# One-hot times running sums: the lower half of every second product moved from VectorE to GpSimd

## The chip, the core and the metric

The kernel runs on one core of a Trainium2 chip. The metric is the device time of one execution in microseconds; a comparison is between medians of several executions.

## The reference, cut to what matters

The reference is a chain of four graph layers over 12500 nodes of 128 features and 200000 edges. Each layer normalises the nodes, gathers along the edges, sums into nodes and adds the result back:

```python
edge_index = jnp.stack([src, dst])
h = jnp.maximum(_layernorm(x, axis=-1), 0.0)
x = x + _L0_gnn_ref(h, edge_attr_128, ..., edge_index)   # sum of edge features per node, MLP
...
x = x + _L1_gnn_ref(h, edge_attr_128, src, dst, ...)      # attention over the edges
...
x = x + _L2_gnn_ref(h, edge_index, ...)                   # forward and backward sums over edges
...
x = x + _L3_gnn_ref(h, edge_index, edge_weight, ...)      # weighted mean, norm
```

None of that arithmetic is touched here. Edges arrive sorted by `dst`. The third layer also needs them grouped by `src`, and the kernel sorts them itself, on the chip: each edge gets a place in a second list. The change lies in the computation of these places.

## The kernel before

The program is a list of phases with a barrier after each: `p_const`, `p_lists`, `p_cells`, `p_rank`, `p_bases`, `p_perm`, and then the layers. Inside a phase every engine runs its own written-out list of instructions in order, and waits on semaphores where it needs another engine's work. The phase of the change is `p_rank` (lines 440 to 674). No transfer of any size runs in it.

The 200000 edges are cut into 121 chunks of 1664 edges, which lie as 13 columns of 128. For each edge, `p_rank` finds its rank among the edges of its chunk with regard to the group (`src` divided by 128, one of 98). Five chunks (`k5`) make a set; there are 25 sets, the last of one chunk. The work per chunk:

- `hot(c)` on VectorE (L536): one-hots of the groups, `OHA`, a 128x13x98 bf16 tile (1274 elements per partition), in a ring of ten buffers.
- TensorE (L652): 13 matmuls of the one-hots with ones (counts) and 13 with a lower triangle (running counts within a column).
- ScalarE (`groups`, L497 to L501, once a set) rounds the counts; `scan` on VectorE (L570, once a set) makes the offsets of the groups; `sums` (L579, once a set) adds offsets and running counts from PSUM into `SUM`.
- The sums need more digits than a bf16 has, so ScalarE (`upper`, L509) writes the upper piece as bf16 into `SP2[..][:, 0]` and VectorE (L595) the rest, the lower piece, into `SP2[..][:, 1]`; this last one raises `sp`.
- `pick(c)` on VectorE (L554): one instruction multiplies the one-hots with both pieces, 2 x 1274 products, into `TM[c % 2]`. There are two buffers of `TM`, so it waits for `pk` of chunk c-2.
- `adds(c)` on TensorE (L639): 14 matmuls with the identity gather the 98 groups of both halves of `TM` into 14 sums per column in PSUM, and raise `pk`.
- `picked(c)` on VectorE (L560): a reduction from PSUM to one number per edge, the rank.
- Beside that ScalarE makes sign tiles (L516) and VectorE (`low`, L544) one-hots of the node within its group, which TensorE multiplies with `OHA` (L660, L665) for node degrees.

The order on VectorE, per set q: the five `hot` of the next set, L595, and then per chunk `pick(c)`, `picked(c-1)`, `low(c+5)`, with `scan` behind the fourth and `sums` behind the fifth chunk. GpSimd does four short instructions at the head of the phase (L475 to L479) and then nothing.

Two other places serve as witnesses in the rows. In `p_l1_nodes` GpSimd multiplies a 128x512 tile with one value per row and block (L2325, `side`) while VectorE runs four `scalar_tensor_tensor` with an operand in PSUM (L2302) and four with both tile operands in SBUF (L2307). L1404 and L2608 to L2614 are GpSimd's other additions and subtractions of tiles: L1404 takes two f32 tiles, L2608 an f32 tile and one broadcast value with a bf16 result, L2610 an f32 and a bf16 tile.

Of the kernel before, what the change touches and what calls it, by code (L numbers as in the profile page):

```python
# [8 lines left out]
ALU = mybir.AluOpType  # L9
# [8 lines left out]
CT = 13  # L18
# [6 lines left out]
def gnn(nc, x, src, dst, ea, ew, u, W1, b1, W2, b2, w, w_r, att, loop_w, Ws, bs, Wd, bd_,  # L25
# [414 lines left out]
    def p_rank():  # L440
# [5 lines left out]
        p = Phase()  # L446
        n, k5 = NCK, 5
# [3 lines left out]
        LOB = WP  # L451
        GD, SX, DT_, SX2 = XR[:, 2450:2578], XR[:, 2578:2676], XR[:, 2676:2804], XR[:, 2804:2902]
        lo = p.sem("lo")
        pk = p.sem("pk")
        sg, sx, gd, dq, dc = (p.sem(k) for k in ("sg", "sx", "gd", "dq", "dc"))
        sgf = [p.sem(f"sgf{i}") for i in range(2)]
        W = 98 * k5
        OHA = [YT[:, 637 * i:637 * i + 637].bitcast(BF16).rearrange("p (t a) -> p t a", a=98) for i in range(2 * k5)]
        TM = [GF[:, 1274 * i:1274 * i + 1274].bitcast(BF16).rearrange("p (k t a) -> p k t a", k=2, a=98) for i in range(2)]
        MSK, LBI = XR[:, 0:W], XR[:, W:2 * W]  # L460
        SUM = XR[:, 2 * W:3 * W]
        SP2 = [XR[:, 3 * W + W * i:4 * W + W * i].bitcast(BF16).rearrange("p (k a) -> p k a", k=2) for i in range(2)]
# [4 lines left out]
        cq, sc_, su, hi, sp = (p.sem(k) for k in ("cq", "sc", "su", "hi", "sp"))  # L467
        LOWF = p.tile([128, 128])
        oh, tt, rk, sm, sl, dv, g, lb, st = (p.sem(k) for k in (
            "oh", "tt", "rk", "sm", "sl", "dv", "g", "lb", "st"))  # L470
        sets = [list(range(c, min(n, c + k5))) for c in range(0, n, k5)]

        @p.on("gpsimd")
        def _(e):
            e.memset(MSK, 1.0).then_inc(g, 1)  # L475
            e.memset(LOWF[:], 1.0).then_inc(g, 1)
            e.wait_ge(g, 2)
            e.memset(MSK.rearrange("p (c a) -> p c a", a=98)[:, :, 0], 0.0)
            e.affine_select(out=LOWF[:], in_=LOWF[:], compare_op=ALU.is_gt, fill=0.0, base=0,  # L479
                            pattern=[[1, 128]], channel_multiplier=-1).then_inc(g, 1)  # L480

        @p.on("sync")
        def _(e):
# [42 lines left out]
        @p.on("vector")  # L526
        def _(e):
            e.wait_ge(g, 3)
            e.tensor_copy(LOWB, LOWF[:]).then_inc(lb, 1)
            e.tensor_tensor(GD[:, 1:128], ID[:, 1:128], ID[:, 0:127], ALU.subtract)  # L530
            e.tensor_tensor(GD[:, 0:1], ID[:, 0:1], ID[:, 127:128], ALU.add).then_inc(gd, 1)
            def hot(c):
                if c >= 2 * k5:
                    e.wait_ge(sgf[1], c - 2 * k5 + 1)
                    e.wait_ge(sm, c - 2 * k5 + 1)
                e.tensor_tensor(OHA[c % (2 * k5)].rearrange("p t (a d) -> p t a d", d=2),  # L536
                                IOB[:, 0:98].rearrange("p (a d) -> p a d", d=2).unsqueeze(1).to_broadcast([128, CT, 49, 2]),
                                AWD[:, CT * c:CT * c + CT, :].unsqueeze(2).to_broadcast([128, CT, 49, 2]), ALU.is_equal
                                ).then_inc(oh, 1)

            def low(c):
                if c >= 2:
                    e.wait_ge(sgf[1], c - 1)
                e.tensor_tensor(LO[c % 2].rearrange("p t (a d) -> p t a d", d=2),  # L544
                                IOB[:].rearrange("p (a d) -> p a d", d=2).unsqueeze(1).to_broadcast([128, TL, 64, 2]),
                                WPD[:, CT * c + TS_:CT * c + CT, :].unsqueeze(2).to_broadcast([128, TL, 64, 2]), ALU.is_equal
                                ).then_inc(lo, 1)

            def pick(c, q):

                if c >= 2:
                    e.wait_ge(pk, c - 1)
                o = 98 * (c % k5)
                e.tensor_tensor(TM[c % 2], OHA[c % (2 * k5)].unsqueeze(1).to_broadcast([128, 2, CT, 98]),  # L554
                                SP2[q % 2][:, :, o:o + 98].unsqueeze(2).to_broadcast([128, 2, CT, 98]), ALU.mult
                                ).then_inc(sm, 1)

            def picked(c):
                e.wait_ge(pk, c + 1)
                e.tensor_reduce(LP[:, CT * c:CT * c + CT], PS[:, 6 + c % 2, 0:14 * CT].rearrange("p (t a) -> p t a", a=14),  # L560
                                AX, ALU.add).then_inc(sl, 1)

            def scan(q):

                m = 98 * len(sets[q])
                o = 1 if q == 0 else 0
                e.wait_ge(cq, 3 * q + 3)
                if q >= 2:
                    e.wait_ge(su, q - 1)
                e.tensor_tensor_scan(LBQ[q % 2][:, o:m], NGA[:, W * q + o - 1:W * q + m - 1], MSK[:, o:m], 0.0, ALU.add, ALU.mult  # L570
                                     ).then_inc(sc_, 1)

            def sums(q):
                m = 98 * len(sets[q])
                e.wait_ge(sc_, q + 1)
                e.wait_ge(rk, sets[q][-1] + 1)
                if q:
                    e.wait_ge(sp, q)
                e.scalar_tensor_tensor(out=SUM[:, 0:m], in0=LBQ[q % 2][:, 0:m], scalar=4.0, in1=PS[:, 2 + q % 2, 0:m],  # L579
                                       op0=ALU.mult, op1=ALU.add).then_inc(su, 1)  # L580
            e.memset(LBQ[0][:, 0:1], 0.0).then_inc(gd, 1)
            e.wait_ge(gd, 2)
            for c in sets[0]:
                hot(c)
            for c in sets[0]:
                low(c)
            scan(0)
            sums(0)
            for q in range(len(sets)):
                if q + 1 < len(sets):  # L590
                    for c in sets[q + 1]:
                        hot(c)
                m = 98 * len(sets[q])
                e.wait_ge(hi, q + 1)
                e.tensor_tensor(SP2[q % 2][:, 1, 0:m], SUM[:, 0:m], SP2[q % 2][:, 0, 0:m], ALU.subtract).then_inc(sp, 1)  # L595
                e.wait_ge(sp, q + 1)
                for c in sets[q]:
                    pick(c, q)
                    if c:
                        picked(c - 1)  # L600
                    if c + k5 < n:
                        low(c + k5)
                    if c == sets[q][3 % len(sets[q])] and q + 1 < len(sets):
                        scan(q + 1)
                if q + 1 < len(sets):
                    sums(q + 1)
            picked(n - 1)
            e.wait_ge(sl, n)
            link = chain(e, dv)
            k = NCK * CT  # L610

            av, wv = AWD[:, :, 0].rearrange("p (c t) -> p c t", t=CT), WP.rearrange("p (c t) -> p c t", t=CT)
            e.wait_ge(sg, n)
            e.wait_ge(sgf[1], n)
            link(e.memset(WP, 0.0))
            for d in range(1, CT):
                q = (XR, GF)[d % 2][:, 0:k].rearrange("p (c t) -> p c t", t=CT)[:, :, d:CT]
                link(e.tensor_tensor(q, av[:, :, d:CT], av[:, :, 0:CT - d], ALU.is_equal))
                link(e.tensor_tensor(wv[:, :, d:CT], wv[:, :, d:CT], q, ALU.add))
            PO, T1, T2 = (v.bitcast(I32) for v in (XR[:, 0:k], GF[:, 0:k], GF[:, k:2 * k]))  # L620
            link(e.tensor_tensor(LP, LP, WP, ALU.add))
            link(e.tensor_copy(PO, LP))
            link(e.tensor_scalar(T1, PO, 2, 127, ALU.arith_shift_right, ALU.bitwise_and))
            link(e.tensor_copy(WPD, T1.unsqueeze(2).to_broadcast([128, k, 2])))
            link(e.tensor_scalar(T2, PO, 9, None, ALU.arith_shift_right))
            link(e.tensor_scalar(T2, T2, 2, None, ALU.arith_shift_left))
            link(e.tensor_scalar(T1, PO, 3, None, ALU.bitwise_and))
            link(e.tensor_tensor(T1, T1, T2, ALU.add))
            link(e.tensor_copy(LPD, T1.unsqueeze(2).to_broadcast([128, k, 2])))

        @p.on("tensor")
        def _(e):
            def adds(c):
                e.wait_ge(sm, c + 1)
                if c >= 2:
                    e.wait_ge(sl, c - 1)
                for a in range(0, 98, 14):
                    for k in range(2):
                        i = e.matmul(PS[:, 6 + c % 2, 0:14 * CT].rearrange("p (t a) -> p t a", a=14), IDB[:],  # L639
                                     TM[c % 2][:, k, :, a:a + 14], start=(a + k == 0), stop=(a == 84 and k == 1))  # L640
                i.then_inc(pk, 1)
            e.wait_ge(lb, 1)
            for q, s in enumerate(sets):
# [3 lines left out]
                for c in s:  # L647
                    o = 98 * (c % k5)
# [19 lines left out]
            for c in range(max(0, sets[-1][-1] + 1 - k5), n):  # L668
                adds(c)
# [2251 lines left out]
```

## Time and profile before

| | us |
|---|---|
| median of 3 executions | 8263.04 (8261.57 to 8265.17) |
| profiled execution | 8272.11 |
| its span, first to last instruction | 8270.4 |
| the chunk loop of `p_rank` (start to end in the span) | 99.6 to 525.5 |
| mean granted clock of TensorE | 0.875 |

The page of the profile has the busy time of each engine over the whole span; stages have different limits, so the stretch of `p_rank` is read from views that were asked for that stretch alone. Of a group of instructions the views give the busy time, the mean duration of one and the idle time of the engine ahead of it with its releaser. VectorE's instructions overlap a little at their ends: what one costs in a row of them is the distance from its start to the next one's start.

### The profile page before, as it was taken

The page shows a single profiled execution, that of the slowest core. Times are in us where ns is not written, and L with a number is a line of the kernel's source. Part 1 is how long each engine was busy: PE and PEld are TensorE (multiplying, and loading weights), DVE is VectorE, ACT ScalarE, POOL GpSimd, SP SyncE. Part 2 cuts the span into 40 slices and gives each one's busy share as a digit, 9 for nine tenths or more (in the row PEclk, how much of TensorE's full clock was granted, in tenths as well). Part 3 has the DMA queues.
Part 4 walks back from the last instruction along what each step waited for, and adds up shares of the span by engine and source line. Part 5 has one row for each costly group of instructions (what it writes and reads, how often), then busy time and mean ns, then how long its engine had stood idle before and what let it go on. Part 6 is the DMA issues. An engine that isn't in the chain of part 4 may idle for free. (4 is left out here: it accounts for less than half of the span.)

```text
span 8270.4 us, 219356 instructions
## 1 busy us (share of the span) xinstructions
PE 6684.7 (81%) x59894; PEld 5664.1 (68%) x59895; DVE 6166.1 (75%) x20052; ACT 3276.2 (40%) x9071; POOL 4362.2 (53%) x5518
## 2 busy tenths in 40 slices
PE   5955577699788888888876988885988884997887
PEld 5855577666466666666675777774987774997775
DVE  7999888733477777777776777776877766887776
ACT  4743333344333333333333540003650005668995
POOL 0000366600277777777733557773657761566771
PEclk8975799899877777777788999998999995999996
DMA  0000466511244444444445877776887763887773
GB/s 24 2 2 1 107 152 152 128 37 37 58 106 107 106 106 106 106 106 106 106 129 190 287 261 208 208 201 172 338 311 207 208 188 120 336 338 216 208 208 115
DMA packets 640402, 1262.20 MB, mean 153 GB/s; under 512 B 121108, under 2 KB 179132, under 8 KB 639896
## 3 DMA queue, kind: packets, MB, share of 16 engines
q1 hardware_dynamic: 418919, 704.46, 25.8%
q0 software_dynamic: 199040, 544.46, 24.4%
q10 hardware_dynamic: 22196, 10.20, 0.4%
q8 instruction: 129, 2.11, 0.1%
q14 instruction: 118, 0.97, 0.0%
HBM read 780.96 MB, written 477.75 MB: 152 GB/s over the span
## 5 line engine op out<-in xcount | busy, mean ns | idle before, releaser
L1214 POOL DMA_INDIRECT GS<-t1d,KI x1564 | 1487.2, 951 | 547.8 <-issue 528.9
L1106 PE MATMUL PS<-w,GS 128*128 128x128 f32 x6128 | 794.7, 282 | 176.3 <-DVE AREA L1048 67.1
L1106 PE MATMUL PS<-w,AREA 128*128 128x128 f32 x6048 | 807.9, 283 | 155.4 <-DVE w L1005 62.5
L1106 PEld LDWEIGHTS PS<-w,GS 128*128 128x128 f32 x6128 | 727.1, 193 | 244.2 <-DVE w L1005 164.2
L1005 DVE TENSOR_TENSOR w<-PS,KI 128x512 f32<-128x512 f32 x964 | 666.5, 691 | 300.6 <-issue 281.1
L1106 PEld LDWEIGHTS PS<-w,AREA 128*128 128x128 f32 x6048 | 721.0, 191 | 242.3 <-DVE w L1005 137.7
L2549 PE MATMUL PS<-AREA 128*128 128x128 bf16 x13392 | 842.5, 220 | 6.4 <-ACT GS L2475 3.5
L2549 PEld LDWEIGHTS PS<-AREA 128*128 128x128 bf16 x13392 | 792.0, 98 | 76.8 <-issue 4.6
L2524 DVE TENSOR_SCALAR AREA<-PS,w 128x1024 bf16<-128x1024 bf16 x558 | 715.9, 1284 | 158.8 <-PE PS L2535 158.7
L2493 POOL TENSOR_TENSOR AREA<-AREA,w 128x192 int32<-128x192 int32 x1116 | 528.1, 504 | 471.6 <-PE PS L2549 293.9
L1665 ACT ACTIVATE w<-PS,w 128x48 f32<-128x48 f32 x1564 | 341.5, 301 | 916.1 <-PE PS L1660 916.1
L2475 ACT ACTIVATE GS<-PS 128x1024 f32<-128x1024 f32 x558 | 571.3, 1024 | 312.8 <-PE PS L2549 301.8
L1106 PE MATMUL PS<-w,XR 128*128 128x128 f32 x3128 | 489.3, 305 | 165.3 <-DVE w L1005 164.4
L1258 POOL DMA_INDIRECT keyd<-AREA x482 | 471.3, 978 | 260.6 <-issue 136.8
L1717 PE MATMUL PS<-w,XR 128*128 128x128 f32 x3128 | 587.1, 345 | 0.0
L1237 POOL DMA_INDIRECT GS<-xbuf,KI x484 | 463.1, 957 | 178.8 <-issue 106.0
L1106 PEld LDWEIGHTS PS<-w,XR 128*128 128x128 f32 x3128 | 416.2, 207 | 198.6 <-DVE w L1005 195.6
L1711 PE MATMUL PS<-w,GS 128*128 128x128 f32 x3128 | 540.2, 330 | 0.0
L1237 POOL DMA_INDIRECT AREA<-xbuf,KI x480 | 458.9, 956 | 146.2 <-issue 110.6
L1717 PEld LDWEIGHTS PS<-w,XR 128*128 128x128 f32 x3128 | 501.2, 244 | 48.9 <-issue 27.9
L1005 DVE TENSOR_TENSOR w<-PS,XR 128x512 f32<-128x512 f32 x558 | 385.9, 692 | 177.7 <-issue 170.9
L1711 PEld LDWEIGHTS PS<-w,GS 128*128 128x128 f32 x3128 | 511.9, 247 | 0.7
(431 smaller groups left out, 14138.4 us busy)
## 6 DMA issues: line engine op xcount, KB each, us to landing
xbuf<-GS SPq DMA_DIRECT2D x558, 512.0 KB
XR<-in_edge_attr SPq DMA_DIRECT2D x780, 256.0 KB
pbuf<-AREA SPq DMA_DIRECT2D x482, 256.0 KB
GS<-t1d,KI POOLq DMA_INDIRECT x1564
AREA<-t2d ACTq DMA_DIRECT2D x121, 64.0 KB
GS<-xbuf,KI POOLq DMA_INDIRECT x484
keyd<-AREA POOLq DMA_INDIRECT x482
AREA<-xbuf,KI POOLq DMA_INDIRECT x480
```

Of the source, the lines that this page charges most:

```text
L1005: return e.tensor_tensor(SEL[s % 3], num.unsqueeze(1).to_broadcast([128, 4, width]), kl.unsqueeze(2).to_broadcast([128, 4, width]), ALU.is ...
L1106: i = e.matmul(PS[:, s % 3, 0:128], feats(s)[0:m, r, 0:D], SELW[s % 3][0:m, width * r:width * r + 128], start=(r == 0), stop=(r == 3))
L1214: e.indirect_dma_start(GS[0:m, s, r, 0:wide], None, table, bass.IndirectOffsetOnAxis(ap=idx[0:m, c:c + 1].bitcast(U32), axis=0)).then_inc( ...
L1237: e.indirect_dma_start(gslot(s), None, buf, bass.IndirectOffsetOnAxis(ap=idx[:, b:b + 1].bitcast(U32), axis=0)).then_inc(ready[s], 16)
L1258: e.indirect_dma_start(keyd, bass.IndirectOffsetOnAxis(ap=SI[:, b:b + 1].bitcast(U32), axis=0), MP[:, 5 * b:5 * b + 5], None).then_inc(sc[ ...
L1665: n = e.activation(U1[i][:, r, :], uv(i)[:, r, :], ACT.Identity, bias=ZC[i][:, r:r + 1])
L1711: n = e.matmul(PS[:, 4 + i, 0:128], GS[0:m, s, r, 0:D], LLW[l][0:m, WD * r:WD * r + 128], start=(r == 0), stop=(r == 3))
L1717: n = e.matmul(PS[:, 4 + i, 128:256], EA[0:m, s, r, :], LLW[l][0:m, WD * r:WD * r + 128], start=(r == 0), stop=(r == 3))
L2475: e.activation(OUT[s % 3], PS[:, 3 + 2 * (s % 2):5 + 2 * (s % 2), :], ACT.Copy).then_inc(ev, 1)
L2493: e.tensor_tensor(WTI[s % UN], TABI[:, bass.ds(held[0][s], 192)], ZI[:, 0:1].to_broadcast([128, 192]), ALU.add).then_inc(wt, 1)
L2524: e.tensor_scalar(OHT[s % 3], PS[:, s % 3, :].bitcast(BF16).rearrange("n (k d) -> n d k", d=2), IPB[:, 0:1], None, ALU.is_equal).then_inc( ...
L2549: i = e.matmul(PS[:, 3 + 2 * (s % 2) + d, 128 * r:128 * r + 128], OHT[s % 3][:, d, 128 * r:128 * r + 128], WT[(2 * s + d) % UN][:, 128 * k ...
```

## The change

For odd chunks (1, 3, ... 119: 60 of 121) VectorE's `pick` makes only the product with the upper piece, 1274 elements, and GpSimd makes the product with the lower piece, 1274 elements, into the other half of the same `TM` buffer. GpSimd waits for the one-hots (`oh`), for the lower piece (`sp`) and for the buffer (`pk`), and raises a new semaphore `smp`. Whoever needs the half or overwrites what GpSimd reads waits for `smp`: `adds` of odd chunks, `hot` ten chunks later, and L595 two sets later. Even chunks are as before.

```diff
         @p.on("gpsimd")
...
+            for c in range(1, n, 2):
+                q = c // k5
+                e.wait_ge(oh, c + 1)
+                e.wait_ge(sp, q + 1)
+                if c >= 2:
+                    e.wait_ge(pk, c - 1)
+                o = 98 * (c % k5)
+                e.tensor_tensor(TM[c % 2][:, 1], OHA[c % (2 * k5)],
+                                SP2[q % 2][:, 1, o:o + 98].unsqueeze(1).to_broadcast([128, CT, 98]), ALU.mult
+                                ).then_inc(smp, 1)
...
             def hot(c):
                 if c >= 2 * k5:
                     e.wait_ge(sgf[1], c - 2 * k5 + 1)
                     e.wait_ge(sm, c - 2 * k5 + 1)
+                    e.wait_ge(smp, max(1, (c - 2 * k5 + 1) // 2))
...
             def pick(c, q):
                 if c >= 2:
                     e.wait_ge(pk, c - 1)
-                o = 98 * (c % k5)
-                e.tensor_tensor(TM[c % 2], OHA[c % (2 * k5)].unsqueeze(1).to_broadcast([128, 2, CT, 98]),
-                                SP2[q % 2][:, :, o:o + 98].unsqueeze(2).to_broadcast([128, 2, CT, 98]), ALU.mult
+                o, h = 98 * (c % k5), 2 - c % 2
+                e.tensor_tensor(TM[c % 2][:, 0:h], OHA[c % (2 * k5)].unsqueeze(1).to_broadcast([128, h, CT, 98]),
+                                SP2[q % 2][:, 0:h, o:o + 98].unsqueeze(2).to_broadcast([128, h, CT, 98]), ALU.mult
                                 ).then_inc(sm, 1)
...
                 m = 98 * len(sets[q])
                 e.wait_ge(hi, q + 1)
+                if q >= 2:
+                    e.wait_ge(smp, (sets[q - 2][-1] + 1) // 2)
                 e.tensor_tensor(SP2[q % 2][:, 1, 0:m], SUM[:, 0:m], SP2[q % 2][:, 0, 0:m], ALU.subtract).then_inc(sp, 1)
...
             def adds(c):
                 e.wait_ge(sm, c + 1)
+                if c % 2:
+                    e.wait_ge(smp, (c + 1) // 2)
```

## Rows read from the trace of the kernel before

**Rows 1.** The page: its span, and busy time of each engine (part 1).

```profile
span 8270.4 us, 219356 instructions
...
PE 6684.7 (81%) x59894; PEld 5664.1 (68%) x59895; DVE 6166.1 (75%) x20052; ACT 3276.2 (40%) x9071; POOL 4362.2 (53%) x5518
```

**Rows 2.** Busy time by stretch: the chunk loop of `p_rank`, and 50 us inside it.

```profile
core 0: us, PE busy (x) PEld busy (x) DVE busy (x) ACT busy (x) POOL busy (x), PEclk, DMA share, GB/s
99.60:525.50 425.90, 376.75 (x6417) 362.64 (x6417) 405.82 (x565) 309.92 (x950) 1.00 (x4) 0.98 0.01 2
...
200.00:250.00 50.00, 45.10 (x783) 43.66 (x783) 49.23 (x70) 37.54 (x116) 0.00 (x0) 1.00 0.01 2
```

**Rows 3.** Groups by line, 125 to 500 us: busy us, mean ns | idle before.

```profile
L554 DVE TENSOR_TENSOR GS<-AREA,XR 128x2548 bf16<-128x2548 bf16 x110 | 162.3, 1476 | 0.8
L639 PE MATMUL PS<-GS,IDB 128*128 128x182 bf16 x1554 | 148.8, 246 | 31.8 <-DVE GS L554 31.8
...
L536 DVE TENSOR_TENSOR AREA<-IOB,AREA 128x1274 bf16<-128x1274 bf16 x110 | 82.3, 813 | 0.0
...
L560 DVE TENSOR_REDUCE AREA<-PS 128x13 f32<-128x182 f32 x110 | 37.5, 341 | 8.0 <-PE PS L639 8.0
```

**Rows 4.** Who waited for whom, 125 to 500 us: us, times, longest.

```profile
PE PS L639 <- DVE GS L554: 31.8, 44, 1.3
...
DVE AREA L560 <- PE PS L639: 8.0, 22, 3.3
```

**Rows 5.** Timeline of VectorE inside `p_rank`: start, us, instruction.

```profile
303.36 1.46 DVE L554 TENSOR_TENSOR GS<-AREA,XR 128x2548 bf16<-128x2548 bf16 x1
304.74 0.34 DVE L560 TENSOR_REDUCE AREA<-PS 128x13 f32<-128x182 f32 x1
305.00 0.55 DVE L544 TENSOR_TENSOR AREA<-IOB,AREA 128x768 bf16<-128x768 bf16 x1
305.46 0.66 DVE L579 SCALAR_TENSOR_TENSOR XR<-w,PS 128x490 f32<-128x490 f32 x1
```

**Rows 6.** GpSimd's tile arithmetic by line: ns min/median/max, first and last start, forms.

```profile
L2608 POOL TENSOR_TENSOR AREA<-AREA,w x121: 397/398/401, 4445.4 to 4917.8; 128x128 bf16<-128x128 f32 x121
L2610 POOL TENSOR_TENSOR AREA<-AREA x121: 425/427/432, 4445.9 to 4918.3; 128x128 f32<-128x128 f32 x121
L2325 POOL TENSOR_TENSOR KI<-XR,RDEG x25: 1033/1035/1124, 4210.9 to 4402.4; 128x512 f32<-128x512 f32 x24, 53x512 f32<-53x512 f32 x1
L1404 POOL TENSOR_TENSOR w<-w,AREA x12: 1267/1268/1272, 1657.4 to 2105.1; 128x512 f32<-128x512 f32 x12
```

**Rows 7.** VectorE's two kinds of instruction beside L2325, same columns.

```profile
L2302 DVE SCALAR_TENSOR_TENSOR w<-PS,w x100: 332/343/352, 4203.0 to 4395.0; 128x128 f32<-128x128 f32 x96, 53x128 f32<-53x128 f32 x4
L2307 DVE SCALAR_TENSOR_TENSOR w<-w x100: 336/341/1216, 4204.2 to 4396.9; 128x128 f32<-128x128 f32 x96, 53x128 f32<-53x128 f32 x4
```

**Rows 8.** Timeline of VectorE and GpSimd at four such places.

```profile
4204.16 1.14 DVE L2307 SCALAR_TENSOR_TENSOR w<-w 128x128 f32<-128x128 f32 x4
...
4210.74 0.86 DVE L2302 SCALAR_TENSOR_TENSOR w<-PS,w 128x128 f32<-128x128 f32 x3
...
4210.90 1.04 POOL L2325 TENSOR_TENSOR KI<-XR,RDEG 128x512 f32<-128x512 f32 x1 [48.26 <-ACT XR L1323]
...
4281.38 1.96 DVE L2307 SCALAR_TENSOR_TENSOR w<-w 128x128 f32<-128x128 f32 x4
...
4281.38 1.03 POOL L2325 TENSOR_TENSOR KI<-XR,RDEG 128x512 f32<-128x512 f32 x1 [2.01 <-ACT XR L1323]
...
4289.70 1.11 POOL L2325 TENSOR_TENSOR KI<-XR,RDEG 128x512 f32<-128x512 f32 x1 [2.48 <-ACT XR L1323]
```

**Rows 9.** Busy time and granted clock (PEclk) in three short stretches of `p_rank`.

```profile
110.00:113.50 3.50, 1.34 (x30) 1.19 (x27) 1.12 (x2) 3.44 (x11) 0.00 (x0) 0.99 0.02 5
113.50:117.10 3.60, 2.48 (x26) 2.06 (x26) 2.20 (x3) 3.60 (x14) 0.00 (x0) 0.50 0.00 0
...
514.00:523.00 9.00, 6.74 (x80) 5.83 (x78) 7.76 (x13) 0.57 (x3) 0.00 (x0) 1.00 0.00 0
```

More of the change, by code:

```diff
@@ L453, in p_rank @@
         lo = p.sem("lo")
-        pk = p.sem("pk")
+        pk, smp = p.sem("pk"), p.sem("smp")
         sg, sx, gd, dq, dc = (p.sem(k) for k in ("sg", "sx", "gd", "dq", "dc"))
```

## The prediction

> **What bounds the kernel now.** I first looked at the page for the whole span [rows 1]: the busy shares there (TensorE 81%, VectorE 75%, GpSimd 53%) are averages over seventeen phases and say nothing about this change. The change lies in one phase, so the next view is the busy time by stretch for that phase alone. Its chunk loop takes 425.9 us, 5% of the span; in a steady 50 us of it VectorE is busy 49.23 us, TensorE 45.10 us and GpSimd not at all [rows 2]. Between 125 and 500 us run 110 chunks [rows 3], so a chunk takes 375 / 110 = 3.41 us; by the shares VectorE works 3.36 us of that and TensorE 3.07 us. The view of waits agrees: TensorE's gathering waits for VectorE's product, 31.8 us in total, while VectorE waits for TensorE only 8.0 us, once a set [rows 4]. So VectorE sets the time of this phase, TensorE is 0.3 us a chunk behind it, and GpSimd is free. Whatever lengthens or shortens VectorE's list by less than that goes into the time at full value.
>
> **What is removed.** The full product of 2548 elements takes 1476 ns, an instruction of the same type and kind with 1274 elements 813 ns [rows 3]. So an odd chunk's `pick` is 0.663 us shorter, and 60 of them 39.8 us. VectorE has nothing else to wait for there, so this is real time as long as TensorE keeps up.
>
> **What is added on GpSimd.** 60 products of 1274 bf16 elements, two tile operands. No such row exists, so I bound it. One tile and one broadcast value: 398 ns for 128 elements and 1035 ns for 512 [rows 6], that is (1035 - 398) / 384 = 1.66 ns an element and 186 ns fixed. Two f32 tiles: 1268 ns for 512 [rows 6], with the same fixed part 2.11 ns an element. An f32 and a bf16 tile: 427 ns for 128 [rows 6], 1.88 ns an element. For 1274 elements these give 2.30, 2.88 and 2.58 us. I take 2.58 us, since its row is the only one that reads a bf16 tile, and keep 2.30 and 2.88 as ends; the lower one is what a second bf16 operand would give if it saved as much as the first. GpSimd's own time is hidden: the product of chunk c may start when `adds(c-2)` is done, while VectorE is in `pick(c-1)`, and it is needed by `adds(c)`, one `pick` later. By GPSIMD Engine Reference, section 3.1, in the Trainium skill, a `tensor_tensor` of 2048 f32 elements takes 4497 ns on GpSimd; an estimate from that page is 4497 x 1274 / 2048 = 2.80 us, and the sum would be some 13 us higher by it than by my 2.58 us.
>
> **What it costs VectorE.** This is the step that decides. In `p_l1_nodes` GpSimd and VectorE work at once. VectorE's instruction with one operand in PSUM does not notice: 332 to 352 ns in all 100 cases, among them some that lie inside GpSimd's 1.04 us [rows 7, 8]. The one with both tile operands in SBUF takes 341 ns in the median but up to 1216 ns [rows 7]. Four of them alone take 1.14 us; four that begin with GpSimd's product take 1.96 us [rows 8]. So VectorE stood still for 0.82 us of GpSimd's 1.03 us, and went on 0.21 us before its end. Where VectorE was first, GpSimd took 1.11 us in place of 1.03 us: it waited for VectorE's instruction in flight, not for the list behind it [rows 8]. I read this as one holder at a time: a GpSimd product that reads SBUF and a VectorE instruction with two SBUF operands exclude each other, and the later one waits.
>
> In `p_rank` nearly all of VectorE's list has two SBUF operands: `hot`, `low`, `pick`, `scan`, L595. Only `picked` and `sums` read PSUM. The trace shows the exclusion for f32 `scalar_tensor_tensor`, not for bf16 `tensor_tensor`; I carry it over. On this the Trainium skill, SBUF — State Buffer, section Who interferes with whom, is wider than the rows: a VectorE instruction with two SBUF inputs, `tensor_tensor` by name, contends with a GpSimd instruction that reads SBUF, and the later one fully blocks. By that page the carried-over step holds; no row here shows it for bf16.
>
> So each GpSimd product stops VectorE for 2.58 - 0.21 = 2.37 us (ends 2.30 - 0.21 = 2.09 and 2.88 - 0.21 = 2.67). What of it is covered: if GpSimd gets its turn when a `pick` ends, the next in VectorE's list is `picked`, which reads PSUM and costs 305.00 - 304.74 = 0.26 us from start to start [rows 5]. In other positions the next one is a `low` or a `pick` and nothing is covered. I take 0.20 us, with ends 0 and 0.26.
>
> **TensorE and the waits.** `adds` of an odd chunk now waits for GpSimd too. What queues behind it on TensorE is the next chunk's L660 and L665, but by the order above the lower half is finished before VectorE's half, so this wait costs nothing; if GpSimd were late, `picked` and the `pick` two chunks on would wait behind it. TensorE has more room than before (3.07 us of work in a chunk of about 4.1 us), so the 8.0 us that VectorE waited for it [rows 4] go: -8 us, with 0 as the other end. The added waits of `hot` and L595 are for products made at least five chunks earlier: nothing. GpSimd's queue holds no transfer in this phase, so nothing is pushed back behind the products. One more cost can't be excluded. The granted clock fell to 0.50, the 1.2 GHz level, after a stretch in which TensorE was busy 1.34 of 3.50 us, while it stayed at 1.00 where it was busy 6.74 of 9.00 us [rows 9]. With 3.07 us of work in about 4.1 us the changed phase is at 75%, like the second, but with pauses of more than a microsecond at each product. If the clock fell once a set and a microsecond of it reached VectorE, that would be 25 us; I take 0 and keep 25 for the upper end.
>
> **The sum.** Per odd chunk -0.663 + 2.37 - 0.20 = +1.51 us; 60 of them +90 us; less 8 us: +82 to +83 us. The profiled execution of 8272.1 us (span 8270.4) becomes 8355 us. It stands 9.1 us above the median of the executions, 8263.04, so the same +83 us on the median gives **8346 us**. Low end: 60 x (2.09 - 0.26 - 0.663) - 8 = +62, 8325 us. High end: 60 x (2.67 - 0.663) + 25 = +145, 8408 us.
>
> **The rivals.**
> 1. *No exclusion for bf16 `tensor_tensor`, so it is faster.* VectorE's list gets 0.33 us a chunk shorter, 3.03 us, and TensorE with 3.07 us becomes the bound. The gain is what VectorE gave up, 39.8 us, less what TensorE's waits let through; I put it at 25 to 40 us, 8223 to 8238, say 8231 us. For it: the rows show the exclusion only for f32. Against it: they show that the kind of operand place decides (PSUM free, SBUF blocked) and not what is computed. It decides from the point where the blocked time falls under 0.663 + 0.20 = 0.86 us. Chance 0.08.
> 2. *Exclusion, but GpSimd is fast on bf16.* If reading 16-bit elements halved the 1.66 ns, the product would take 186 + 1274 x 0.83 = 1.24 us, the block 1.03 us, and the sum 60 x (1.03 - 0.20 - 0.663) - 8 = +2 us: 8265 us, no change. Against it: one bf16 operand brought the two-tile price only from 2.11 to 1.88 ns. Chance of under 0.2%: 0.05.
> 3. *Exclusion, no help from bf16, clock dips:* +104 to +145 us, 8367 to 8408 us. The f32 row of 2.11 ns and the pauses on TensorE speak for it. Chance 0.25.
> 4. *The change doesn't do what it says:* VectorE's unbroken list keeps GpSimd out, the lower halves come late, and VectorE runs into `pk` two chunks on and stands there while GpSimd works. VectorE's stop then has another name but the same length, without the cover: 60 x (2.37 - 0.663) = +102 us, 8365 us. The 1.11 us row speaks against it [rows 8]. Chance 0.07.
>
> **How the numbers follow.** The forecast itself, exclusion with 2.30 to 2.58 us a product, has 0.55. Rivals 2 (0.05), 3 (0.25), 4 (0.07) and 1 (0.08) take the rest. The range shall hold 8 in 10: it has to take in the forecast's own 8325 to 8367, nearly all of rivals 3 and 4, and part of the way to rival 2 (a product of 1.9 us gives 60 x (1.69 - 0.20 - 0.663) - 8 = +42): 8305 to 8410 us. Left out are rivals 1 and most of 2. About 0.2%, 17 us, is what a measurement of this kernel can tell from no change: faster 0.08 (rival 1), same 0.05 (rival 2), slower 0.87 (the others).
>
> **What will show it.** If the steps hold: in the phase's stretch GpSimd is busy 60 x 2.6 = 155 us; the phase is some 80 us longer, and nothing outside it moves; single instructions of L554, L544 or L536 show maxima over 2 us, while L560 stays at its length when it lies beside a product; L554 of odd chunks that are not blocked takes 0.81 us. Wrong would be: two-operand instructions that run at their old length beside a product (rival 1), a product of 1.3 us (rival 2), a granted clock under 1.00 in the middle of the phase (rival 3), or TensorE waiting mostly for GpSimd (rival 4).

## The result, and the profile after

The changed kernel takes 8333.87 us in the median of 8 executions, the kernel before 8265.68 us in 8 of the same comparison: a ratio of 1.0083, 95% interval 1.0072 to 1.0094. It is 68 us slower, inside the range and 12 us under the forecast of 8346 us.

The page of after, its head and its first part, answers to [rows 1]:

```profile
span 8328.4 us, 219500 instructions
...
PE 6699.7 (80%) x59894; PEld 5675.6 (68%) x59895; DVE 6237.1 (75%) x20052; ACT 3277.0 (39%) x9071; POOL 4530.1 (54%) x5578
```

GpSimd has 60 instructions and 168 us of busy time more, VectorE 71 us more with the same number of instructions and 60 of them halved. VectorE's longer time is the loss itself. The busy time by stretch (columns as in [rows 2]) and the reduction that ends each chunk (line view: ns min/median/max, first and last start) show where it lies:

```profile
99.60:600.00 500.40, 399.40 (x6417) 378.10 (x6417) 484.19 (x565) 311.54 (x950) 175.39 (x64) 0.95 0.01 2
200.00:250.00 50.00, 42.12 (x716) 40.01 (x713) 49.78 (x58) 33.51 (x102) 18.64 (x7) 0.98 0.01 2
...
L571 DVE TENSOR_REDUCE AREA<-PS x121: 329/334/351, 128.4 to 596.7; 128x13 f32<-128x182 f32 x121
```

The same line of the kernel before:

```profile
L560 DVE TENSOR_REDUCE AREA<-PS x121: 333/340/350, 128.2 to 523.3; 128x13 f32<-128x182 f32 x121
```

The last chunk ends at 596.7 in place of 523.3 us: the chunk loop is 73.4 us longer, while the span of this execution is 58.0 us longer. The rest of the program, far from the change, was 15 us shorter in this one profile. Of that, 10 us are the spread of executions: the profiled execution of before (8272.11 us) lies 6.4 us above the median of 8265.68 us, that of after (8330.06 us) 3.8 us below its own median. In the profiles of the experiments the rest of the program does not follow the loop either: 1.6 us longer than before in x2, whose loop is as long as before, 4.1 us shorter in x1, whose loop is 122 us longer, and 12.8 us shorter in x4, whose loop is 45 us longer. Where those microseconds go was not followed. Below, effects inside the loop are read from the loop, the change as a whole from the medians.

VectorE is now busy 49.78 of 50 us, TensorE only 42.12 [rows 2]. Groups by line from 125 to 560 us (columns as in [rows 3]) name the instructions that grew:

```profile
L555 DVE TENSOR_TENSOR AREA<-IOB,AREA 128x768 bf16<-128x768 bf16 x110 | 168.2, 1529 | 0.0
L488 POOL TENSOR_TENSOR GS<-AREA,XR 128x1274 bf16<-128x1274 bf16 x55 | 160.4, 2915 | 292.2 <-DVE XR L608 209.2 <-PE PS L654 83.1
...
L547 DVE TENSOR_TENSOR AREA<-IOB,AREA 128x1274 bf16<-128x1274 bf16 x109 | 81.5, 807 | 0.0
L565 DVE TENSOR_TENSOR GS<-AREA,XR 128x2548 bf16<-128x2548 bf16 x54 | 79.5, 1472 | 0.3
...
L565 DVE TENSOR_TENSOR GS<-AREA,XR 128x1274 bf16<-128x1274 bf16 x55 | 44.4, 808 | 0.4
```

The halved `pick` takes 808 ns, the full one 1472 ns: 0.664 us saved, as read from [rows 3]. But `low` (L555), which nobody changed, takes 1529 ns in the mean where L544 takes 0.55 us [rows 5]: 110 x (1529 - 549) = 108 us over 55 products, 1.96 us for each. The line view of L555 and of GpSimd's product:

```profile
L555 DVE TENSOR_TENSOR AREA<-IOB,AREA x121: 539/559/2757, 105.5 to 579.1; 128x768 bf16<-128x768 bf16 x121
...
L488 POOL TENSOR_TENSOR GS<-AREA,XR x60: 2412/2820/3655, 121.5 to 588.4; 128x1274 bf16<-128x1274 bf16 x60
```

The timeline of VectorE and of GpSimd shows one such place (start, us, instruction), to be held beside [rows 5] and [rows 8]:

```profile
305.57 1.47 DVE L565 TENSOR_TENSOR GS<-AREA,XR 128x2548 bf16<-128x2548 bf16 x1
306.97 0.33 DVE L571 TENSOR_REDUCE AREA<-PS 128x13 f32<-128x182 f32 x1
307.22 2.51 DVE L555 TENSOR_TENSOR AREA<-IOB,AREA 128x768 bf16<-128x768 bf16 x1
309.66 0.81 DVE L565 TENSOR_TENSOR GS<-AREA,XR 128x1274 bf16<-128x1274 bf16 x1
...
306.84 2.48 POOL L488 TENSOR_TENSOR GS<-AREA,XR 128x1274 bf16<-128x1274 bf16 x1 [1.61 <-PE PS L654]
```

GpSimd is released by `adds` at 306.84 us, while VectorE is in a full `pick`, and gets its turn when that one ends. The reduction from PSUM passes beside it in 0.33 us. The `low` behind it, with two SBUF operands, hangs until GpSimd is through and ends 1.96 us late. Then GpSimd is free and the halved `pick` runs at its 0.81 us. The gain of 0.66 us stands right behind the loss of 1.96 us that it was bought with.

### The profile page after: what moved, and what is told of

The parts are those of the page before. It is cut to its first block and busy times, and to the rows that moved or that the text cites. A ratio compares the mean times of both kernels' runs of the same rounds, so it can differ in the third digit from the quotient of the medians.

```text
span 8328.4 us, 219500 instructions
## 1 busy us (share of the span) xinstructions
PE 6699.7 (80%) x59894; PEld 5675.6 (68%) x59895; DVE 6237.1 (75%) x20052; ACT 3277.0 (39%) x9071; POOL 4530.1 (54%) x5578
## 3 DMA queue, kind: packets, MB, share of 16 engines
q8 instruction: 129, 2.11, 0.1%
## 5 line engine op out<-in xcount | busy, mean ns | idle before, releaser
L1732 PEld LDWEIGHTS PS<-w,XR 128*128 128x128 f32 x3128 | 501.6, 244 | 48.9 <-issue 27.9
## 6 DMA issues: line engine op xcount, KB each, us to landing
XR<-in_edge_attr SPq DMA_DIRECT2D x780, 256.0 KB
pbuf<-AREA SPq DMA_DIRECT2D x482, 256.0 KB
```

The source lines that it names most:

```text
L1732: n = e.matmul(PS[:, 4 + i, 128:256], EA[0:m, s, r, :], LLW[l][0:m, WD * r:WD * r + 128], start=(r == 0), stop=(r == 3))
```

## The experiments

Theory: a GpSimd instruction that reads SBUF and a VectorE instruction with two SBUF operands exclude each other, and the loss is the time for which VectorE is shut out. Rivals: the new waits, the uneven chunks, the gaps on TensorE, or any GpSimd work at all. All times are against the kernel before, run in the same comparison (8263.56 us for x1, x2, x4 and x7, 8266.77 us for x3, x5 and x6). The diffs are cut. Those of x1 and x7 start from the changed kernel, those of x2, x3 and x4 from x1, those of x5 and x6 from the kernel before.

**x1, the product without the change.** VectorE's full product and TensorE's gathering as before (the lines that put VectorE's product back are not shown); GpSimd makes the products into a scratch tile, one after the other.

```diff
-                e.tensor_tensor(TM[c % 2][:, 1], OHA[c % (2 * k5)],
+                e.tensor_tensor(SCR[:], OHA[c % (2 * k5)],
...
-                if c % 2:
-                    e.wait_ge(smp, (c + 1) // 2)
```

> The kernel before, and beside it GpSimd makes the same 60 products into a scratch tile that nobody reads; VectorE keeps its full products, TensorE waits for nothing new. Theory (a GpSimd product and a VectorE instruction with two SBUF operands exclude each other): VectorE's list is as long as before and is stopped 60 times for 1.96 us, as the 55 lengthened L555 in the trace of after show: +118 us, less up to 9 us of waits for TensorE that go: +109 to +118 us, about 8375 to 8383 us. Rival (the loss comes from the new wait of the gathering for GpSimd, or from VectorE's halved products): both are absent here, so within +10 us of before.

Measured: 8387.39 us, 1.0151 (1.0134 to 1.0167), 124 us slower. The rival of the gathering's new wait and of the halved products is out: neither is there, and the loss is greater. The waits of `hot` and L595 for `smp` are still in; x2 settles those. The line view:

```profile
L490 POOL TENSOR_TENSOR w<-AREA,XR x60: 2396/2754/3704, 121.1 to 637.0; 128x1274 bf16<-128x1274 bf16 x60
L557 DVE TENSOR_TENSOR AREA<-IOB,AREA x121: 542/549/2770, 105.6 to 626.1; 128x768 bf16<-128x768 bf16 x121
L567 DVE TENSOR_TENSOR GS<-AREA,XR x121: 1452/1474/3697, 121.0 to 642.0; 128x2548 bf16<-128x2548 bf16 x121
```

Here some `pick` (L567) are shut out as well as `low`, and a `pick` has no reduction ahead of it as cover: the longest loses 3697 - 1474 = 2223 ns, where a `low` behind a reduction loses 1.96 us. The groups of 125 to 500 us:

```profile
L567 DVE TENSOR_TENSOR GS<-AREA,XR 128x2548 bf16<-128x2548 bf16 x86 | 142.2, 1654 | 0.6
...
L557 DVE TENSOR_TENSOR AREA<-IOB,AREA 128x768 bf16<-128x768 bf16 x86 | 119.6, 1390 | 0.0
```

Against their lengths in the kernel before (1476 and 549 ns) the two lines lose 15.3 and 72.3 us over 43 products, 2.04 us each, 122 us for 60. The loop agrees: its last reduction begins at 645.6 us, 122.3 us later than before. That is the few microseconds above what was expected.

**x2, GpSimd writes and reads nothing.** Each product is replaced by two fills.

```diff
-                e.tensor_tensor(SCR[:], OHA[c % (2 * k5)], ...
+                e.memset(SCR2[:], 0.0)
+                e.memset(SCR[:], 0.0).then_inc(smp, 1)
```

> As x1_extra_product, with the same waits, but instead of each product GpSimd fills two scratch tiles of 1274 elements with zeros: it works for about as long (two times some 1.2 us, from 1.96 us for 2232 elements in the trace of before) and reads nothing. Theory, with reading as what excludes: no stop of VectorE, -5 to +5 us, about 8265 us. Rival (any GpSimd instruction that uses SBUF stops VectorE, or the waits and semaphores cost): +100 us or more.

Measured: 8269.21 us, 1.0004 (0.9994 to 1.0014): no difference, with every wait of x1 in place. The medians lie 5.7 us apart, just over the expected band, but not in the loop: its last reduction begins at 522.6 us, before at 523.3 us.

```profile
L491 POOL MEMSET w<- x60: 1160/1161/1162, 121.9 to 516.6; 128x1274 bf16 x60
L557 DVE TENSOR_TENSOR AREA<-IOB,AREA x121: 547/552/560, 105.1 to 511.4; 128x768 bf16<-128x768 bf16 x121
```

Two fills of 1161 ns are 2.3 us of GpSimd work in the same places, and neither engine's durations in these lines spread by more than 13 ns. So neither GpSimd's activity nor its writing costs, nor the waits; what is left is its reading, which x3 takes up.

**x3, one operand read.** A copy of the one-hots in place of the product.

```diff
-                e.tensor_tensor(SCR[:], OHA[c % (2 * k5)], ...
+                e.tensor_copy(SCR[:], OHA[c % (2 * k5)]).then_inc(smp, 1)
```

> As x1_extra_product, but GpSimd copies the one-hots to the scratch tile: one SBUF operand read, 1274 elements. If reading as such excludes: each copy of duration d stops VectorE for d - 0.20 - 0.26 us; with d between 1.3 us (an estimate from the fill of 2232 elements in 1.96 us) and 2.4 us (the product) that is +50 to +118 us. If only a GpSimd instruction with two operands excludes: within 10 us of before.

Measured: 8311.73 us, 1.0056 (1.0039 to 1.0073), 45 us slower, some 5 us under the expected band.

```profile
L490 POOL COPY w<-AREA x60: 1248/1607/2510, 121.4 to 559.4; 128x1274 bf16<-128x1274 bf16 x60
L555 DVE TENSOR_TENSOR AREA<-IOB,AREA x121: 540/558/1600, 105.7 to 552.6; 128x768 bf16<-128x768 bf16 x121
...
L555 DVE TENSOR_TENSOR AREA<-IOB,AREA 128x768 bf16<-128x768 bf16 x100 | 94.3, 943 | 0.0
```

The last line is the group of 125 to 500 us. One operand excludes too. The shortest copy takes 1248 ns, less than the estimated 1.3 us, and 60 x (1.248 - 0.20 - 0.26) = 47 us is what the theory gives for it. The Trainium skill says in SBUF — State Buffer, section Who interferes with whom, that a VectorE instruction with two SBUF inputs contends with a GpSimd instruction that reads SBUF and not with one that only writes it. By that sentence x1 and x3 must lose and x2 must not: the runs agree, +124 and +45 us against no difference.

**x4, a shorter product.** 6 of the 13 columns.

```diff
-                e.tensor_tensor(SCR[:], OHA[c % (2 * k5)], ... [128, CT, 98]
+                e.tensor_tensor(SCR[:, 0:6], OHA[c % (2 * k5)][:, 0:6], ... [128, 6, 98]
```

> As x1_extra_product, with 588 of the 1274 elements (6 of 13 columns) in each GpSimd product. Theory: the stop goes with the time in which GpSimd streams. A product takes 186 + 588 x 1.75 = 1.21 us (1.75 ns from the shortest product of after, 2412 ns), the stop is 1.21 - 0.20 - 0.26 = 0.75 us, 60 times +45 us, less up to 9: +36 to +45 us, about 8301 to 8310 us. Rival (a fixed price of handing over, whatever the length): +109 to +118 us as in x1_extra_product.

Measured: 8304.43 us, 1.0051 (1.0034 to 1.0068), 41 us slower.

```profile
L490 POOL TENSOR_TENSOR w<-AREA,XR x60: 1207/1565/2470, 122.4 to 561.9; 128x588 bf16<-128x588 bf16 x60
```

The shortest product takes 1207 ns, as worked out. The price goes with the length: 588 elements cost a third of what 1274 cost, less than in proportion, since by the theory the 0.20 us at the end and the cover by the reduction come off a short product as they come off a long one. A fixed price of handing over is out.

**x7, every chunk.** The change for all 121 chunks.

```diff
-            for c in range(1, n, 2):
+            for c in range(n):
...
-                o, h = 98 * (c % k5), 2 - c % 2
+                o, h = 98 * (c % k5), 1
```

> The change carried to all 121 chunks: GpSimd makes every product with the lower piece, VectorE only those with the upper piece. Theory: 121 x (1.96 - 0.664) = +157 us, less up to 9: +148 to +157 us, about 8413 to 8422 us. Rival (the loss is a matter of uneven chunks, of odd ones waiting for GpSimd between even ones): less per product than with every second chunk, under +100 us. Rival (TensorE's clock falls once the loop has more gaps): more than +200 us.

Measured: 8438.11 us, 1.0213 (1.0196 to 1.023), 175 us slower, 17 us above the expected band. Per product 1.44 us, against 68 / 60 = 1.14 us in the change: unevenness is not the cause. By the groups of 125 to 500 us:

```profile
L555 DVE TENSOR_TENSOR AREA<-IOB,AREA 128x768 bf16<-128x768 bf16 x78 | 137.8, 1767 | 0.0
L565 DVE TENSOR_TENSOR GS<-AREA,XR 128x1274 bf16<-128x1274 bf16 x78 | 133.9, 1717 | 0.5
...
L571 DVE TENSOR_REDUCE AREA<-PS 128x13 f32<-128x182 f32 x78 | 26.4, 338 | 5.9 <-PE PS L653 5.8
```

`low` loses 1.22 us and `pick` 0.91 us in the mean, 2.1 us a product, and 121 x (2.1 - 0.664) = 174 us. GpSimd's turn begins less often just ahead of a reduction: some of its products follow each other directly (two from 298.26 us on take 5.68 us together), and the second meets a `pick`, which has no cover. TensorE's granted clock was lower in this stretch, 0.92 in the mean. But over the whole loop VectorE's reduction waited for TensorE 12.2 us, against 9.4 us before: that is 3 us of 175, so the clock rival is out.

**x5, the saving alone.** For odd chunks one product with the sums as fp16; no GpSimd.

```diff
+                if c % 2:
+                    e.tensor_tensor(TMH[:, 0], OHA[c % (2 * k5)],
+                                    SH[q % 2][:, o:o + 98].unsqueeze(1).to_broadcast([128, CT, 98]), ALU.mult
+                                    ).then_inc(sm, 1)
+                    return
```

> Only what the change takes off VectorE, without GpSimd: for odd chunks VectorE multiplies the one-hots once, with the running sums as fp16 (whole numbers up to 1958, which fp16 holds), which ScalarE writes as a third copy; the other half of that buffer is zeroed once, so TensorE gathers as many columns as before. Theory: 60 x 0.664 = -40 us as long as TensorE, 0.3 us a chunk behind, keeps up: -25 to -40 us, about 8225 to 8240 us. With x1_extra_product it adds up to what the change did: +113 - 40 = +73. Rival (the halved product isn't worth its length, because TensorE or ScalarE is the real bound): -10 us or less.

Measured: 8246.11 us, 0.9977 (0.9967 to 0.9987), 21 us faster, under the expected 25 to 40 us. Busy time and groups of 125 to 500 us:

```profile
125.00:500.00 375.00, 350.09 (x6100) 340.81 (x6098) 348.29 (x533) 303.80 (x916) 0.00 (x0) 1.00 0.01 3
...
L572 DVE TENSOR_REDUCE AREA<-PS 128x13 f32<-128x182 f32 x118 | 40.6, 344 | 25.5 <-PE PS L651 25.5
```

TensorE is busy 350 us and VectorE 348 us of 375: TensorE has become the bound, and VectorE waits for it 25.5 us where it was 8.0 us [rows 4]. So by this run even a GpSimd that costs nothing would have brought about 20 us, under the 25 to 40 us at which rival 1 was priced.

The medians of x1 and x5 do not add up to the change as expected: +124 - 21 = +103 us, against +68 us. The loops show why: the saving is cut short only where TensorE has no room. The last reduction of x1 begins 48.9 us later than that of the changed kernel (645.6 against 596.7 us). A full saving, 60 x 0.664 = 39.8 us, the smaller stop, 60 x (2.04 - 1.96) = 4.8 us, and 10.1 - 4.9 = 5.2 us less of VectorE's waits for TensorE's gathering make 49.8 us. So in the changed kernel the 40 us are there in full.

**x6, a version that beats both.** The lower piece exists because bf16 can't hold sums up to 1958 (1664 edges, with each of the 98 groups rounded up to a multiple of 4: 1664 + 98 x 3); fp16 can. One piece for all chunks: no lower product, no L595, half the gatherings.

```diff
-                e.tensor_tensor(TM[c % 2], OHA[c % (2 * k5)].unsqueeze(1).to_broadcast([128, 2, CT, 98]),
-                                SP2[q % 2][:, :, o:o + 98].unsqueeze(2).to_broadcast([128, 2, CT, 98]), ALU.mult
+                e.tensor_tensor(TM[c % 2], OHA[c % (2 * k5)],
+                                SP2[q % 2][:, o:o + 98].unsqueeze(1).to_broadcast([128, CT, 98]), ALU.mult
...
-                    for k in range(2):
-                        i = e.matmul(..., IDB[:], TM[c % 2][:, k, :, a:a + 14], ...)
+                    i = e.matmul(..., IDH[:], TM[c % 2][:, :, a:a + 14], ...)
```

> A version meant to beat both: the running sums as one fp16 piece for all chunks. No lower piece, so L595 goes, VectorE's product has 1274 elements in every chunk, and TensorE gathers 7 times per chunk instead of 14; GpSimd does nothing. VectorE: 121 x 0.664 + 25 x 0.66 = -97 us. TensorE: 3.07 us a chunk less 7 of 14 gatherings at about 80 ns from start to start, 2.5 us; ScalarE: 37.54 of 50 us, 2.56 us a chunk, the next bound. Expected: -60 to -95 us, about 8170 to 8205 us. Rival (mixed bf16 and fp16 operands run at half rate on VectorE): the product would stay at about 1.4 us and only -15 to -30 us come.

Measured: 8207.24 us, 0.993 (0.9913 to 0.9946), 60 us faster than before and some 127 us faster than the change, at the weak end of what was expected. The mixed product runs at 815 ns, so the half-rate rival is out. What takes the rest, from the groups and the view of waits of 125 to 500 us:

```profile
L557 DVE TENSOR_TENSOR GS<-AREA,XR 128x1274 f16<-128x1274 bf16 x119 | 97.0, 815 | 0.3 <-ACT XR L511 0.3
...
DVE AREA L563 <- PE PS L638: 43.4, 25, 3.5
PE PS L659 <- ACT AREA L518: 40.5, 70, 1.9
```

VectorE now waits for TensorE and TensorE for ScalarE's sign tiles, so by the waits ScalarE is the next bound. No run tests that, and the three engines are busy nearly alike: from 150 to 440 us VectorE 256.6, ScalarE 256.0 and TensorE 255.3 of 290 us.

## Why the prediction was right or wrong

- **The bound.** VectorE set the time of the loop, as the shares of [rows 2] and the waits of [rows 4] said, and x5 shows how near TensorE is.
- **What is removed.** 0.664 us for 60 chunks, as forecast, and in the changed kernel worth its full 40 us, as the loops of x1 and of the change show (under x5).
- **The exclusion.** It carries over from f32 `scalar_tensor_tensor` [rows 7, 8] to bf16 `tensor_tensor`. This decided the sign; x1 shows it without the rest of the change, x2 and x3 show that GpSimd's reading is the condition, and L571 (329 to 351 ns) that a reduction from PSUM is free of it. `low` reads neither of the two tiles that GpSimd reads, so it is not one tile asked for twice. A VectorE instruction with a single operand, in SBUF, was not run beside a product. Rival 1 falls here, rival 2 too: GpSimd was not quick enough to break even.
- **GpSimd's product: mis-sized.** I took 2.58 us from the row with one bf16 operand; alone it takes 2.40 us (x1) to 2.41 us (the change), nearer to the lower end of 2.30 us that I had for two bf16 operands. The estimate from GPSIMD Engine Reference, section 3.1, in the Trainium skill was 2.80 us, from f32; the trace has 2.41 us for bf16, and that decides.
- **The cover: a little too small.** VectorE lost 1.96 us for each product; 2.41 - 0.20 - 1.96 leaves 0.25 us covered, for which I took 0.20. That is the reduction's 0.25 us from start to start (306.97 to 307.22); a `pick` of x1 without it loses 2.22 us. In x1 and x7 less is covered in the mean, 0.1 to 0.2 us: it depends on what stands behind the instruction in flight when GpSimd's turn comes.
- **The waits for TensorE.** I let all 8.0 us go. Over the whole loop VectorE's reduction waited 9.4 us before and 4.9 us after: -4.5 us. The added wait of `hot` cost nothing (L547 has 0.0 us of idle time before it), but not for my reason: it is for products of the set just ended, one to five chunks old and not five at least.
- **Together:** 60 x (1.96 - 0.664) - 4.5 = +73 us against +73.4 us in the loop and +68 us in the medians; forecast +83. The difference of 10 us to the loop is the product's length, 60 x 0.17 = 10 us; the cover (-3 us) and the waits (+3.5 us) cancel. The 5 us between the loop of one profile and the medians were not followed.
- **Rival 3** (f32 price, clock) falls with the product's length. Its sign came in part: the granted clock was 0.98 from 200 to 250 us, before 1.00 [rows 2], and 0.95 over the loop. VectorE did not feel it, as its shorter waits show. **Rival 4** falls too: the gathering waited for GpSimd 8.7 us at most and for VectorE 43.7 us, as the lines of the next point say.
- **The wait of the gathering: its reason was wrong for the first odd chunk of some sets.** I said that the lower half is finished before VectorE's half. Where a set begins with an odd chunk, GpSimd and VectorE start on it together, and GpSimd ends last: its product that starts at 302.24 us takes until 305.23 us, VectorE's half is done at 302.95, and TensorE, through with its counts, begins to gather at 305.33 us. The view of waits from 99.6 to 600 us (us, times, longest) has twelve such waits, and the profile finds no releaser for them:

```profile
PE PS L654 <- DVE GS L565: 43.7, 67, 1.9
...
PE PS L654 <- issue: 8.7, 12, 2.4
DVE AREA L571 <- PE PS L654: 4.9, 3, 2.1
```

  I put the 8.7 us down to GpSimd by their place and by the end of the product just ahead of the one at 305.33. They cost TensorE time that it has to spare: VectorE's reduction waited 4.9 us in all.
- **Signs that did not come:** `hot` (L547, at most 824 ns) was never shut out, since GpSimd's products all lie in the part of a set with the `pick`. And GpSimd's busy time of 175 us is more than the 155 us forecast, since an instruction that waits for its turn counts as busy: the 2915 ns mean of L488 holds some 0.5 us of waiting.

## What to carry to other kernels

Work moved to an idle GpSimd beside a busy VectorE wasn't free in any run here in which GpSimd read SBUF: while it read, VectorE's instructions with two SBUF operands stood still, but for the last 0.2 us. By that such a move pays only if GpSimd's time for it, less about 0.2 us and what VectorE can do from PSUM meanwhile, is under what VectorE saves; here that was 1.96 against 0.66 us. What GpSimd did without a loss beside such a list is to write (x2); and what helped VectorE most was to need the product no longer, as in x6.

## What the runs showed of the hardware that was not expected

A GpSimd copy with one bf16 operand excludes VectorE as a product does: it costs VectorE 0.79 us of its 1248 ns, beside what the reduction covers (x3: L555's mean of 943 ns against 549 ns, two chunks to a copy), while fills of 1161 ns ran beside VectorE with no trace in either (x2). VectorE goes on 0.1 to 0.2 us before the end that the profile gives for GpSimd's instruction: a `pick` of x1 loses 2.22 us to a product of 2.40 us, and in the place shown above the `low` ends at 309.73 us, so its own 0.55 us begin 0.14 us before the product's end at 309.32 us. The Trainium skill, SBUF — State Buffer, Terms, has the pair of ports held for the full instruction; by these rows the shut-out is shorter by that much than the span in the profile. And a GpSimd product of two bf16 tiles takes 1207 ns for 588 and 2396 ns for 1274 elements (x4, x1), 1.73 ns an element, near to the 1.66 ns of a tile and one broadcast value [rows 6] and not to the 2.11 ns of two f32 tiles.
